# Transposes on TensorE instead of by DMA, weight loads interleaved, output stores on another queue

### Which function is being tuned?

```python
xn = layernorm(x)                                  # over 1024 channels
x  = x + attn(xn) + ffn(xn)

# attn, per segment of 2048 tokens: tokens 0, 4, 8, ... (512 of them), 16 heads of 64
q, k, v = split(xi @ w_in.T + b_in)
p = softmax(where(causal, q @ k.T / 8, -1e9))
attn = (p @ v) @ w_out.T + b_out                   # zero for the other tokens

# ffn, per token: a shared gated unit of width 256, and 8 experts of width 128
shared = (silu(xn @ ws1) * (xn @ ws2)) @ ws3
g = top-6 of softmax(xn @ wr), normalised to sum 1, zero elsewhere
routed = sum_e g[e] * (silu(xn @ w1[e]) * (xn @ w2[e])) @ w3[e]
ffn = shared + routed
```

### What was edited?

Four things change.

- The transposing DMAs go. TensorE transposes weight chunks, normalised tiles and attention outputs into two PSUM banks (T0, T1), and VectorE copies them to SBUF. These banks replace F, so the tail alternates between Q and K instead of Q, K and F; the small transpose of the gates now uses Q.
- The feed-forward weight loads are interleaved with the attention chunks in the list from which loads are issued, on three semaphores (shared and router, W1/W2, W3).
- Transposes of normalised tiles are issued one tile later than before (except where a group is forced to completion).
- The store of the result is issued by SyncE instead of GpSimd.

```diff
-                n = em("sync", lambda sy, sl=sl, dst=dst: sy.dma_start(
-                    out=dst, in_=WinNat[:, sl, :], transpose=True),
-                    waits=[("swin%d" % sl, 16 * (mi // 2 + 1))],
-                    inc="swt%d" % sl, k=16)
+                            ins = t.transpose(bview[tb][:, ci, :],
+                                              WinNat[:, sl, 128 * ci:128 * (ci + 1)],
+                                              ident[:])
...
+                tr = em("tensor", mk_wtr(),
+                        waits=[("swin%d" % sl, 16 * (mi // 2 + 1)), ("sg", sg_done)] + bw(tb),
+                        inc="sp")
+                tr_read[sl] = ("sp", tr)
...
+                ev = em("vector",
+                        lambda v, tb=tb, dst=dst: v.tensor_copy(dst, bview[tb][:, :, :]),
+                        waits=[("sp", tr)], inc="sv")
...
+        _chunks = [_mk_chunk_item(m) for m in worder[:24]]
+        _wo = [_mk_chunk_item(m) for m in worder[24:]]
+        witems = (_chunks[0:6] + _ffn_shared + _chunks[6:8] + _ffn_exp[0:2]
+                  + _chunks[8:10] + _ffn_exp[2:4] + _chunks[10:12] + _ffn_exp[4:6]
+                  + _chunks[12:16] + _ffn_exp[6:8] + _chunks[16:18] + _ffn_exp[8:10]
+                  + _chunks[18:20] + _ffn_exp[10:12] + _chunks[20:22] + _ffn_exp[12:14]
+                  + _chunks[22:24] + _ffn_exp[14:16] + _ffn_w3 + _wo)
...
-            n = em("sync", lambda sy, rb=rb, q=q, xsl=xsl: sy.dma_start(
-                out=XN[:, rb, :, 128 * q:128 * (q + 1)],
-                in_=xn_tm[:, xsl, :], transpose=True),
-                waits=evw, inc="sxt%d" % rb, k=16)
+                        ins = t.transpose(bview[tb][:, ci, :],
+                                          xn_tm[:, xsl, 128 * ci:128 * (ci + 1)], ident[:])
...
+            cev = em("vector", lambda v, rb=rb, q=q, tb=tb: v.tensor_copy(
+                XN[:, rb, :, 128 * q:128 * (q + 1)], bview[tb][:, :, :]),
+                waits=evw, inc="sv")
...
-            if i >= len(lnq) or lnp["pre"] <= i:
+            if i >= len(lnq) or lnp["pre"] <= i + 1:
...
-            n = em("sync", lambda sy, hp=hp: sy.dma_start(
-                out=OFM[:, hp, :].rearrange("p (j t) -> p j t", j=NQ, t=P),
-                in_=OT[:, :, :], transpose=True),
-                waits=evw, inc="sot", k=16)
+                        ins = t.transpose(bview[tb][:, j, :], OT[:, j, :], ident[:])
...
+            cev = em("vector", lambda v, hp=hp, tb=tb: v.tensor_copy(
+                OFM[:, hp, :], bview[tb][:, 0:NQ, :]), waits=evw, inc="sv")
...
-                fbl = ["Q", "K", "F"]
...
-                        bn = fbl[(2 * q + Hh) % 3]
+                        bn = "Q" if Hh == 0 else "K"
...
-                        em("gpsimd", lambda g, seg=seg, r=r, q=q, Hh=Hh, dst=dst: g.dma_start(
+                        em("sync", lambda sy, seg=seg, r=r, q=q, Hh=Hh, dst=dst: sy.dma_start(
                             out=ov[seg, r, q][:, 512 * Hh:512 * (Hh + 1)],
                             in_=dst),
                             waits=[("sacc%d" % sl4, 16 * state["acc_uses"][sl4])],
```

More of the change, by code:

```diff
@@ L106, in build_nc @@
         sel = A(nc.sbuf_tensor("sel", [E, E * P], BF16))
-        pF = A(nc.psum_tensor("pF", [P, 512], F32))
-        ptg = A(nc.psum_tensor("ptg", [P, CI, P], BF16))
+        ptT0 = A(nc.psum_tensor("ptT0", [P, CI, P], BF16))
+        ptT1 = A(nc.psum_tensor("ptT1", [P, CI, P], BF16))
         pQ = A(nc.psum_tensor("pQ", [P, 512], F32))
@@ L118, in build_nc @@
         sbuf_left = nc.sbuf_bytes_remaining if isinstance(nc.sbuf_bytes_remaining, int) else nc.sbuf_bytes_remaining()
-        sem_names = ["sg", "sp", "sv", "sa", "sb", "swf", "swin0", "swin1",
-                     "swt0", "swt1", "sxt0", "sxt1", "sot",
+        sem_names = ["sg", "sp", "sv", "sa", "sb", "swfa", "swfb", "swfc", "swin0", "swin1",
                      "sx0", "sx1", "sacc0", "sacc1", "sacc2", "sacc3",
@@ L151, in em @@
             return None
-        bank = {n: None for n in ["F", "G", "Q", "K", "A0", "A1", "B0", "B1"]}
-        bview = {"F": pF[:, :], "G": ptg[:, :, :], "Q": pQ[:, :], "K": pK[:, :],
+        bank = {n: None for n in ["T0", "T1", "Q", "K", "A0", "A1", "B0", "B1"]}
+        bview = {"T0": ptT0[:, :, :], "T1": ptT1[:, :, :], "Q": pQ[:, :], "K": pK[:, :],
                  "A0": pA[:, 0, :], "A1": pA[:, 1, :],
@@ L192, in build_nc, with _mk_chunk_item @@
                   4, 12, 5, 13, 6, 14, 7, 15] + list(range(24, 32))
-        widx = {m: i for i, m in enumerate(worder)}
+        widx_chunk = {}
         witems = []
-        def _mk_chunk_item(mi, m):
+        def _mk_chunk_item(m):
             def item():
+                mi = wmi[0]
+                wmi[0] += 1
                 sl = mi % 2
@@ L203, in item, with mk_wtr, f @@
                    waits=[tr_read[sl]], inc="swin%d" % sl, k=16)
+                tb = "T%d" % sl
+                def mk_wtr(sl=sl, tb=tb):
+                    def f(t):
+                        ins = None
+                        for ci in range(CI):
+                            ins = t.transpose(bview[tb][:, ci, :],
+                                              WinNat[:, sl, 128 * ci:128 * (ci + 1)],
+                                              ident[:])
+                        return ins
+                    return f
+                tr = em("tensor", mk_wtr(),
+                        waits=[("swin%d" % sl, 16 * (mi // 2 + 1)), ("sg", sg_done)] + bw(tb),
+                        inc="sp")
+                tr_read[sl] = ("sp", tr)
                 if m < 16:
@@ L209, in item @@
                     dst = Wo[:, :, 128 * (m - 24):128 * (m - 23)]
-                n = em("sync", lambda sy, sl=sl, dst=dst: sy.dma_start(
-                    out=dst, in_=WinNat[:, sl, :], transpose=True),
-                    waits=[("swin%d" % sl, 16 * (mi // 2 + 1))],
-                    inc="swt%d" % sl, k=16)
-                tr_read[sl] = ("swt%d" % sl, n)
-                wch_ready[m] = ("swt%d" % sl, n)
-            return item
-        for mi, m in enumerate(worder):
-            witems.append(_mk_chunk_item(mi, m))
@@ L221, in _mk_ffn_item @@
[L221 to L231, removed]
@@ L232, in build_nc @@
-        for e in range(E):
[L233 to L239, removed]
+                ev = em("vector",
+                        lambda v, tb=tb, dst=dst: v.tensor_copy(dst, bview[tb][:, :, :]),
+                        waits=[("sp", tr)], inc="sv")
@@ new lines, in item, with _mk_ffn_item @@
+                bank[tb] = ("sv", ev)
+                wch_ready[m] = ev
+            return item
+        def _mk_ffn_item(fn, sem):
+            return lambda: em("gpsimd", fn, inc=sem, k=16)
+        wmi = [0]
+        _ffn_shared = [
+            _mk_ffn_item(lambda g: g.dma_start(
+                out=Wr[:], in_=dwr.rearrange("(ci p) e -> p ci e", p=P)), "swfa"),
+            _mk_ffn_item(lambda g: g.dma_start(
+                out=Ws1[:], in_=dws1.rearrange("(ci p) i -> p ci i", p=P)), "swfa"),
+            _mk_ffn_item(lambda g: g.dma_start(
+                out=Ws2[:], in_=dws2.rearrange("(ci p) i -> p ci i", p=P)), "swfa"),
+            _mk_ffn_item(lambda g: g.dma_start(
+                out=Ws3[:], in_=dws3.rearrange("(k p) c -> p k c", p=P)), "swfa"),
+        ]
@@ new lines, in build_nc @@
+        _ffn_exp = []
+        for e in range(E):
+            _ffn_exp.append(_mk_ffn_item(lambda g, e=e: g.dma_start(
+                out=W1[:, e], in_=dw1[e].rearrange("(ci p) i -> p ci i", p=P)), "swfb"))
+            _ffn_exp.append(_mk_ffn_item(lambda g, e=e: g.dma_start(
+                out=W2[:, e], in_=dw2[e].rearrange("(ci p) i -> p ci i", p=P)), "swfb"))
+        _ffn_w3 = [_mk_ffn_item(lambda g: g.dma_start(
+            out=W3[:], in_=dw3.rearrange("e p c -> p e c")), "swfc")]
+        _chunks = [_mk_chunk_item(m) for m in worder[:24]]
@@ new lines, in build_nc @@
+        _wo = [_mk_chunk_item(m) for m in worder[24:]]
[4 more added lines that the diff above has]
+                  + _chunks[22:24] + _ffn_exp[14:16] + _ffn_w3 + _wo)
+        for i, m in enumerate(worder):
+            pass
@@ L240, in build_nc @@
+        widx = {}
+        _pos = {id(c): None for c in _chunks}
+        for pos, it in enumerate(witems):
+            for ci_, m in zip(_chunks + _wo, worder):
+                if it is ci_:
+                    widx[m] = pos
+        swfa_done = 16 * 4
+        swfb_done = 16 * 16
+        swfc_done = 16 * 1
+        wptr = [0]
         wptr = [0]
@@ L307, in ln_pre @@
             lninfo[(seg, j)] = {"cxn": cxn, "xsl": xsl}
-        xtuses = {0: 0, 1: 0}
         def ln_tr(seg, j):
@@ L314, in ln_tr, with mk_tr, f @@
             xsl = info["xsl"]
-            rb = r % 2
-            evw = [("sv", info["cxn"])] + ([state["xnbuf_free"][rb]] if q == 0 else [])
-            xtuses[rb] += 1
-            n = em("sync", lambda sy, rb=rb, q=q, xsl=xsl: sy.dma_start(
```

(95 more changed lines are left out.)

### What does the profiler show before the change?

The page is one execution under the profiler, slowest core; times in us unless marked ns, Lnnn a source line. Parts: engine busy times, 40 slices in busy tenths (PEclk is TensorE's granted clock), DMA queues, the critical chain, the costliest instruction groups (busy, mean ns, idle before and its releaser), DMA issues.

```text
span 1113.0 us, 10822 instructions; the slowest of 8 cores (1093.8 to 1113.0 us)
## 1 busy us (share of the span) xinstructions
PE 689.1 (62%) x3616; PEld 289.0 (26%) x3616; DVE 218.2 (20%) x484; ACT 284.3 (26%) x476; POOL 135.1 (12%) x197
## 2 busy tenths in 40 slices
PE   0035333660007997894894786787999884895960
PEld 0012111220003443341341332333443332342320
DVE  1111210220001301511502401412320430320300
ACT  0113320430001113513513514534111531511110
POOL 3000000002310012012012012000002102102012
PEclk9997665875557999996996997888999988897985
DMA  5523348538992027226326254300004706404233
GB/s 87 111 66 67 71 85 107 116 62 119 145 117 39 1 48 146 72 41 145 80 49 152 65 114 95 72 6 16 5 3 93 171 1 132 95 17 88 48 65 86
DMA packets 121029, 86.20 MB, mean 77 GB/s; under 512 B 97168, under 2 KB 99216, under 8 KB 120976
## 3 DMA queue, kind: packets, MB, share of 16 engines
q0 software_dynamic: 40080, 49.84, 26.4%
q1 hardware_dynamic: 80896, 35.66, 15.5%
HBM read 66.11 MB, written 16.78 MB: 74 GB/s over the span
## 4 chain that ended last, share of the span: by engine, by line
PE 42%; DMA 25%; issue 10%; ACT 10%; DVE 7%; POOL 3%; SPq 2%; DVEq 0%; ACTq 0%; POOLq 0%
PE pA L708 7%; DMA WinNat<-x 7%; PE pB L708 6%; DMA osb<-x 6%; PE pA L374 4%; PE pQ L771 4%; PE pA L656 4%; DMA XF<-x 3%; PE pA L390 3%; PE pB L656 2%; PE pK L771 2%; DVE st_s L280 2%; DVE HP L729 2%; DMA W<-w 2%; DMA WinNat<-w_in 2%
## 5 line engine op out<-in xcount | busy, mean ns | idle before, releaser
L708 PE MATMUL pA<-XN,W 128*128 128x512 bf16 x512 | 130.7, 414 | 88.1 <-ACT HS L670 71.5
L374 PE MATMUL pA<-XN,Wqk 128*128 128x512 bf16 x128 | 50.9, 569 | 114.3 <-DMA XN<-xn_tm 74.0
L708 PE MATMUL pB<-XN,W 128*128 128x512 bf16 x512 | 115.7, 379 | 0.0
L708 PEld LDWEIGHTS pA<-XN,W 128*128 128x128 bf16 x512 | 51.3, 105 | 164.1 <-issue 119.7
L793 POOL DMA_DIRECT2D osb<-x x32 | 28.4, 886 | 391.6 <-ACT osb L788 391.2
L606 PE MATMUL pB<-Wr,XN 128*128 128x8 bf16 x256 | 7.7, 167 | 102.5 <-DMA W<-w 92.8
L708 PEld LDWEIGHTS pB<-XN,W 128*128 128x128 bf16 x512 | 50.1, 98 | 60.4
L729 DVE TENSOR_TENSOR HP<-s1e,pB 128x1024 bf16<-128x1024 bf16 x32 | 39.1, 1221 | 106.4 <-PE pB L708 73.8
L678 DVE TENSOR_TENSOR HS<-HS,pB 128x512 bf16<-128x512 bf16 x16 | 10.5, 685 | 244.6 <-ACT HS L670 234.0
L725 ACT ACTIVATE s1e<-pA 128x1024 bf16<-128x1024 f32 x32 | 32.8, 1024 | 88.8 <-PE pA L708 88.6
L374 PEld LDWEIGHTS pA<-XN,Wqk 128*128 128x128 bf16 x128 | 15.6, 130 | 141.9 <-issue 139.4
(11 more groups left out here) (139 smaller groups left out, 894.9 us busy)
## 6 DMA issues: line engine op xcount, KB each, us to landing
XF<-x SPq DMA_DIRECT2D x32, 512.0 KB, 5.6
osb<-x POOLq DMA_DIRECT2D x32, 256.0 KB, 4.5
out<-osb POOLq DMA_DIRECT2D x32, 256.0 KB, 2.5
WinNat<-x POOLq DMA_DIRECT2D x32, 256.0 KB, 4.7
out<-WinNat POOLq DMA_DIRECT2D x32, 256.0 KB, 2.5
WinNat<-w_in POOLq DMA_DIRECT2D x24, 256.0 KB, 5.4
W<-w POOLq DMA_DIRECT2D x16, 256.0 KB, 21.7
WinNat<-w_out POOLq DMA_DIRECT2D x8, 256.0 KB, 4.6
```

The lines of the kernel that those rows point to most:

```text
L374: t.matmul(pA[:, 0, :], Wqk[:, ci, 128 * hp:128 * (hp + 1)], XN[:, 0, ci, :], start=(ci == 0), stop=False)
L708: ins = t.matmul(bview[bn], Wx[:, e, ci, :], XN[:, rb, ci, :], start=(ci == 0), stop=(ci == CI - 1))
```

### How fast was the old version?

| what | before |
|---|---|
| time, median of 2 runs | 1109.31 us (1102.98 to 1115.64) |
| the profiled execution | 1114.55 us, span of its slowest core 1113.0 us |
| TensorE matmul busy | 689.1 us, 62% of the span |
| VectorE busy | 218.2 us, 20% |
| ScalarE busy | 284.3 us, 26% |
| granted TensorE clock, mean of the core | 0.825 |
| granted clock, 100 to 290 us / 340 to 450 us | 0.64 / 0.91 |
| chain that ended last: TensorE / DMA | 42% / 25% of the span |

### What happened to the run time?

The kernel now needs 11.7% less time.

The changed kernel takes 977.2 us where the kernel before takes 1108.8 us (medians of 11 and 10 executions): a ratio of 0.883, 95% interval 0.879 to 0.886. The experiments were timed later, beside a kernel before that then took 1116.6 us (1108.4 us for the run with chunks transposed by DMA), so a difference of less than some 10 us between one of them and the changed kernel rests on the profiles and not on the times.

The account below looks back on a forecast made before the run. The prediction took late weights in attention 0 and tails waiting on accumulating loads as the bounds. It summed 1109 - 118 - 50 - 27 + 20 = 934 us, less 15 for the clock: 920 us predicted, range 860 to 990.

Parts of the forecast that it names:

- 50 for tails: Tails in feed-forward groups: up to four accumulating loads in flight, so some 50 of TensorE's 71.5 us waiting go.
- 20 for copies and loads of x: Added cost: 15 us for transposes and copies falling into feed-forward groups, perhaps another 5 for loads of x behind stores.
- 15 for the clock: Whole kernel: the clock, 0.64 in the starved attention, should rise when gaps close, worth 15 us more.
- forecast were 118: Before the first feed-forward group: feed-forward weights flow under attention, start near 225 us, 118 us gained.
- attention 0 begins near 65 us: Attention of segment 0: begins near 65 us, takes some 125, then waits some 35 for W3 and eight output chunks.
- the term put at 5 us: SyncE's queue: loads of x standing behind stores cost perhaps another 5 us.
- The last tail: End of the span: of 55 us, about 27 go with up to four accumulating loads in flight.
- Added work: 80 groups of transposes with VectorE copies: 64 at 0.8 us, 16 at 0.4, 58 us in all, mostly hidden by attention 0.
- the charge of 15 us on the groups: Feed-forward groups, where VectorE and ScalarE alternate without slack: 15 us for the transposes and copies falling there.
- the 163 us: Attention 0 and the wait behind it: of 269 us, about 163 are waiting, as attention 1 takes 106.6.
- The way to a slower kernel: Chunk loads behind bulk weights stall attention 0, tails stay DMA-bound, 58 us of copies on path: 1167 us; slower, chance 0.02.

### Why the prediction came out as it did

The forecast was 920 us, 860 to 990; measured were 977.2. Direction, range and the place of the largest gain were right; the gain was 57 us smaller than forecast. By the profiles some 16 us are missing in the part before the first feed-forward group, some 6 in the last tail and some 32 in between (forecast there: 50 for tails, less 20 for copies and loads of x, and 15 for the clock if they are counted there; measured: 12.8). That last step was wrong by far.

**The main cause of the gain: weights reach TensorE earlier.** The first feed-forward product moved from 343.1 to 241.0 us, 102.1 of the 135.5 us by which the span shrank; forecast were 118. Two parts make it. The first is the interleaving of the feed-forward loads: with the old load list alone put back, the changed kernel took 1020.3 us, 43 more. The second is order in SyncE's queue, where a chunk's transposing DMA stood behind the transposes of the head pair before: in the kernel before with the new list alone, attention 0 and the wait behind it still took 192.3 us; with the transposes of tiles and attention outputs taken from that queue as well, and the weight chunks still transposed by DMA, they took 142.6. Those two kernels differ also in transposing tiles one tile later and in not waiting for W3 before the first group, and these were not tested apart. Each part alone brings the first expert product from 353.1 us to about 290 (288.9 and 293.0), both bring it to 249.2. The forecast had named both, loads asked for too late and chunks held up in SyncE's queue.

**Chunks on TensorE were taken for part of the gain; there they cost more than they bring.** The step was: attention 0 begins near 65 us, takes some 125, then waits some 35 for W3 and the output chunks. It began at 53.8, and from there 187 us passed instead of 160, so an earlier start hid part of the miss. With only the chunks given back to transposing DMAs that stretch took 142.6 us and the kernel 942.0 us, 35 fewer in all, although the lead-in (the time up to the first Q product) went back to 73.4. The changed kernel's chain at the end of one head pair shows one reason (start us, us, what):

```profile
90.79 1.14 DVE st_s L315
...
94.20 0.68 DVE XN L364
94.88 0.34 DVE OFM L609
95.36 1.86 PE ptT L211 x16
...
97.63 2.83 PE pA L427 x8
```

Chunks, tiles and attention outputs share two PSUM banks. The next pair's chunks wait for a bank until VectorE has done a tile's layer norm and both copies, so the order that held them up before has come back in VectorE's queue: pairs start 18.5 us apart (97.6 to 116.2) instead of 22.3 (102.2 to 124.6, before), and TensorE waits 20.5 us in six places for that copy of the attention output. The other reason is the eight output chunks, which TensorE transposes ahead of the first group: of the 44.6 us that the stretch lost to the kernel with DMA chunks, 20.0 lie behind the last pair's K product. A kernel in which the chunks have banks of their own was not run. The Trainium skill, "VectorE: DVE Perf Modes", section "Rules for kernel authors", says to transpose 128x128 on TensorE where a PSUM destination will do, and by DMA otherwise. For the chunks under attention the runs disagree: there 187.2 us passed with TensorE and 142.6 with DMA. In the lead-in TensorE is the better choice by 19.6 us, but by the trace for another reason than the transposes' own speed: the first load of x, issued at 41.1 us behind the transposing DMAs of six chunks, is issued at 1.1 us once they have left SyncE's queue. In both places what stood ahead of a transfer counted for more.

**The mis-sized term: tails inside the feed-forward groups.** The step was that some 50 of 71.5 us of TensorE's waiting go once several accumulating loads can be in flight, and that loads of x standing behind stores cost perhaps another 5. The wait it named, behind the shared unit's activation, did fall, from 71.5 to 14.8 us. Not all of that was the store's doing: with the store back on GpSimd it was 31.3. And two others took its place. TensorE waits 9.1 us for one of the tail's banks, now two instead of three, to be emptied (none before; 20.4 with the store on GpSimd), which the sum had no term for. Above all, a load of x behind eight waiting stores held up ScalarE, and with it the next experts' activation: that wait rose from 16.6 to 40.7 us, and is 12.2 with the store on GpSimd. So the two feed-forward stretches and attention 1 together gained only 12.8 us. With the loads of x issued ahead of the stores, and nothing else moved, the kernel took 940.7 us, 36.5 fewer, and the stretch from the first feed-forward product to the last tail took 660.5 us (242.4 to 902.9) against 702.0, and 714.8 before. Of these 54.3 us against the kernel before, 44.7 lie in the feed-forward groups and 9.6 in attention 1, so nearly the forecast gain was there to be had, but only with another order in SyncE's queue: the term put at 5 us was worth some 36. The Trainium skill, "TensorE: Matmul & The Clock Gate", section "Architectural detail: the array is 16× 32×32, not 1× 128×128", states that ScalarE and VectorE take their instructions strictly first in, first out. The trace agrees: ScalarE sat idle for 10.06 us until that load landed, with the experts' activation ready behind it since about 409 us, when its products were done.

**The last tail** gained 20.6 us where 27 were forecast, and the store's move makes all of it: with the store back on GpSimd the tail took 54.4 us instead of 34.5, and the kernel 1001.6 us. Three other kernels with the new tail took 30.5 to 32.2 us for it, so its length is good to some 4 us. The forecast counted on four accumulating loads in flight; the chain of the new tail still runs through one accumulating load, a store of 7.28 us and the result slot that it frees.

**Added work.** The copies were priced at 0.8 and 0.4 us, 58 us in all; they take 0.68 to 0.69 and 0.42 us, 50.7 in all (32 x 0.684 + 32 x 0.691 + 16 x 0.418). What they cost on the path was not isolated, nor was the charge of 15 us on the groups; with the loads of x moved, the groups came out 44.7 us shorter than before with every copy in place, so the copies did not keep that gain away.

**A boundary read too late.** The forecast put the waiting in attention 0 at the difference between 269 us and the 106.6 us of attention 1, and took 673.3 us for the start of attention 1. That was TensorE's resumption after 10.9 us of waiting; the start was at 658.0, so attention 1 took 121.8 us, and the 163 us should have been 147.

**Clock.** It was forecast to rise as the gaps close, and did (0.825 to 0.867 as a mean of the core, 0.68 to 0.74 in attention 0). What that alone is worth was not isolated.

The way to a slower kernel that the forecast named, chunk loads held up by bulk weights, shows only faintly: the new list alone made the lead-in of the kernel before 14 us longer and its first expert product 64 us earlier.

### What carries over to other kernels?

An in-order queue is a place in the program, not only a transfer path: for each transfer ask what stands ahead of it and when that can start. Moving work to another engine removes such a wait only if the work is not behind the same event there; here the weight chunks left SyncE's queue and met the same head pair again at two shared PSUM banks. Issue a load the moment its slot comes free, ahead of stores that have yet to wait for their data, and when a wait vanishes from a profile, look at once which wait took its place.

### What did the runs show that was not expected?

A transposing DMA of a chunk into Wqk lands in 2.9 us (median, at most 6.6) in the kernel before. With the chunks transposed by DMA between interleaved weight loads, the median was 5.9 us and the longest 27.0, and SyncE's issue of one took up to 4.7 us instead of at most 1.8 (instructions on tile Wqk; for the second line us min/median/max from issue to landing):

```profile
L211 SPq DMA_TRANSPOSE Wqk<-WinNat x16: 1231/1528/4722, 12.5 to 174.6; - x16
...
DMA to landing us min/median/max: 2.7/5.9/27.0
```

Even so that kernel was the faster one: its transfers were slower, but began earlier.

Eight 128x128 transposes on TensorE take 1.01 us in the lead-in and 0.62 us at 412.9 us; single ones are recorded with medians of 311 ns up to the first feed-forward group and of 219 ns (normalised tiles) behind it. In attention 0 the granted clock is 0.74 on the mean, between its levels of 1.2 and 2.4 GHz, and 0.91 in the feed-forward groups of segment 0, which would fit. But in the lead-in the profile shows a granted clock of 1.00 and the slow times, and the first eight Q products there take 3.57 us, against 1.73 at 554.5. So the row of the granted clock did not tell TensorE's speed in that stretch, where it had hardly worked; why stays open.
